# A scratch in device memory stored head by head instead of node by node, in a fused graph attention kernel

**Profiler page.** One profiled execution on the slowest core, in us unless ns is written; L12 is line 12 of the kernel. 1 busy time (PEld: TensorE's weight loads), 2 busy tenths in 40 slices (PEclk: granted clock), 3 DMA queues, 4 the chain that ended last, 5 costly groups with the idle time before them and its releaser, 6 DMA issues.

```text
span 398.7 us, 10363 instructions
## 1 busy us (share of the span) xinstructions
PE 352.5 (88%) x2840; PEld 336.6 (84%) x2840; DVE 347.7 (87%) x928; ACT 322.4 (81%) x1187; POOL 280.1 (70%) x309
## 2 busy tenths in 40 slices
PE   0048679999999999999999999999999999999944
PEld 0038569999999999999999999999999999988932
DVE  0977769999999999999999999999999988777742
ACT  1002779899999999999999999999999899999431
POOL 2722488888878686868788787878787878786500
PEclk9999989999999999999999999999999999999985
DMA  8914537354535364544445555342343342321111
GB/s 232 292 41 103 99 92 136 75 138 79 137 89 151 69 137 98 140 97 116 109 108 133 104 123 108 76 95 83 90 90 80 82 78 72 80 68 39 42 53 53
DMA packets 46696, 40.77 MB, mean 102 GB/s; under 512 B 11952, under 2 KB 38192, under 8 KB 46640
## 3 DMA queue, kind: packets, MB, share of 16 engines
q1 hardware_dynamic: 46352, 39.60, 41.4%
q10 hardware_dynamic: 288, 0.52, 0.7%
HBM read 31.59 MB, written 8.52 MB: 101 GB/s over the span
## 4 chain that ended last, share of the span: by engine, by line
PE 80%; DVE 5%; ACT 4%; DMA 4%; issue 4%; SPq 1%; POOL 1%; DVEq 0%; ACTq 0%; POOLq 0%
PE p_xl L466 16%; PE p_xl L486 14%; PE p_o L502 14%; PE p_o L436 8%; PE p_xl L511 7%; PE p_xl L419 7%; PE p_turn L429 6%; PE p_hT L494 3%; PE p_o L446 2%; DMA a_scr<-xl 2%; DMA arow<-in_L_gnn_W_dram 1%; ACT z L342 1%; ACT e L370 1%; DMA arow<-a_scr 1%; PE p_o L455 1%
## 5 line engine op out<-in xcount | busy, mean ns | idle before, releaser
L309 POOL TENSOR_TENSOR h1T_lo<-h1T,h1T_hi 128x512 fp32r<-128x512 f32 x64 | 82.2, 1284 | 62.5 <-DVE h1T_hi L594 62.5
L299 POOL TENSOR_TENSOR zpre<-arow,maskT 128x512 f32<-128x512 f32 x64 | 90.8, 1419 | 18.6 <-DMA arow<-a_scr 18.5
L370 ACT ACTIVATE e<-z,minus_top 128x128 f32<-128x128 f32 x256 | 99.6, 403 | 0.0
L342 ACT ACTIVATE z<-zpre,xl 128x128 f32<-128x128 f32 x256 | 81.5, 399 | 3.6 <-POOL zpre L299 3.5
L502 PE MATMUL p_o<-probT,xl 128*128 128x128 f32 x512 | 68.9, 278 | 3.2 <-ACT probT L350 3.2
L466 PE MATMUL p_xl<-w_hi,h1T_hi 128*128 128x258 f32 x256 | 69.8, 304 | 1.0 <-DVE xl L602 0.5
L288 POOL TENSOR_TENSOR prob<-e,rden 128x512 f32<-128x512 f32 x64 | 67.1, 1049 | 0.0
L502 PEld LDWEIGHTS p_o<-probT,xl 128*128 128x128 f32 x512 | 62.9, 193 | 4.3 <-ACT probT L350 4.3
L466 PE MATMUL p_xl<-w_lo,h1T_hi 128*128 128x258 f32 x256 | 64.4, 282 | 0.0
L486 PE MATMUL p_xl<-w_hi,hT_hi 128*128 128x260 f32 x256 | 54.4, 294 | 6.4 <-DVE xl L617 6.3
L393 ACT ACTIVATE elu_exp<-p_o,minus_one 128x512 f32<-128x512 f32 x64 | 43.9, 686 | 17.4 <-PE p_o L502 17.2
(11 more groups left out here) (80 smaller groups left out, 836.3 us busy)
## 6 DMA issues: line engine op xcount, KB each, us to landing
arow<-a_scr SPq DMA_DIRECT2D x64, 256.0 KB, 4.2
xs<-in_x_dram SPq DMA_DIRECT2D x16, 512.0 KB, 6.1
out_dram<-result SPq DMA_DIRECT2D x64, 128.0 KB, 3.3
adj_raw<-in_adj_dram SPq DMA_DIRECT2D x16, 256.0 KB, 4.9
a_scr<-xl SPq DMA_DIRECT2D x64, 2.0 KB, 2.6
arow<-in_L_gnn_W_dram SPq DMA_DIRECT2D x4, 128.0 KB, 5.9
w<-in_L_gnn_W_dram SPq DMA_DIRECT2D x1, 512.0 KB, 6.8
zpre<-in_L_gnn_att_src_dram ACTq DMA_DIRECT2D x1, 256.0 KB, 4.7
```

Source lines behind the costliest of these rows:

```text
L299: pool.tensor_tensor(slots(zpre[:, q]), arow[:, b % 4].rearrange("p (s a) -> p a s", a=4), maskT[:, g % MS, c].unsqueeze(1).to_broadcast([ ...
L309: pool.tensor_tensor(h1T_lo[:, q], h1T[:, q], h1T_hi[:, q].bitcast(fp32), ALU.subtract)\
L342: last = act.activation(z[:, q, its], zpre[:, q, its], ACT.Prelu, bias=xl[:, b % XS, 1, FEAT + a:FEAT + a + 1], alpha=SLOPE)
L370: last = act.activation(e[:, q, its], z[:, q, its], ACT.Exp, bias=minus_top[:, q, a:a + 1], accum_out=den[:, q, a:a + 1])
```

**Old kernel.**

| | before |
|---|---|
| time, median of 3 (lowest to highest) | 400.96 us (400.78 to 401.43) |
| profiled execution: time; span | 400.6 us; 398.7 us |
| mean granted TensorE clock | 0.979 |
| busy: PE, DVE, ACT, POOL | 88%, 87%, 81%, 70% of the span |
| DMA packets; under 512 B of them | 46696; 11952 |
| chain of waits: PE, DVE, ACT, DMA | 80%, 5%, 4%, 4% |
| chain of waits, scratch store; scratch load | 2%; 1% |
| PE's idle time that ended on another engine, 60 to 350 us | 0.9 us, 2 waits |
| scratch store, issue to landing, median | 2.6 us over the whole run |
| scratch load, issue to landing, median | 4.2 us over the whole run |

**Task.**

```python
h = jnp.maximum(_layernorm(x, axis=-1), 0.0)          # x: 64 x 128 x 256
# gat_layer(x, mask, W, a_src, a_dst, bias, concat), layer 1: H = 4, F = 128; layer 2: H = 1, F = 256
xl = (x @ W).reshape(B, N, H, F)
asrc = jnp.einsum('bnhf,hf->bnh', xl, a_src)
adst = jnp.einsum('bnhf,hf->bnh', xl, a_dst)
e = jax.nn.leaky_relu(asrc[:, :, None, :] + adst[:, None, :, :], NEG_SLOPE)
e = jnp.where(mask[..., None], e, NEG_INF)
attn = jax.nn.softmax(e, axis=1)
out = jnp.einsum('bsdh,bshf->bdhf', attn, xl)
# then: h = elu(layer 1); h = layer 2; x + h
```

**Patch.** The scratch has its two dimensions swapped: [64, 4, 128] in place of [64, 128, 4]. The store writes each node's 4 terms 512 bytes apart. The load still reads 512 values in the order in which they lie, so they arrive head by head, and GpSimd's addition reads them with step 1 instead of step 4.

```diff
-        a_scr = nc.dram_tensor("a_scr", [NB, N, H], fp32, kind="Internal").ap()
+        a_scr = nc.dram_tensor("a_scr", [NB, H, N], fp32, kind="Internal").ap()
...
-                    sp.dma_start(arow[:, b % 4], a_scr[b].rearrange("s a -> (s a)").partition_broadcast(128))\
+                    sp.dma_start(arow[:, b % 4], a_scr[b].rearrange("a s -> (a s)").partition_broadcast(128))\
                       .then_inc(S[f"arow_in{b % 4}"], 16)
                 b = t + 3
                 if graph(b):
                     wait(sp, "xl_ready", b + 1)
-                    sp.dma_start(a_scr[b], xl[:, b % XS, 0, FEAT:XW]).then_inc(S[f"acol_out{b % 4}"], 16)
+                    sp.dma_start(a_scr[b].rearrange("a s -> s a"), xl[:, b % XS, 0, FEAT:XW], allow_slow_non_contiguous=True)\
+                     .then_inc(S[f"acol_out{b % 4}"], 16)
...
-                    pool.tensor_tensor(slots(zpre[:, q]), arow[:, b % 4].rearrange("p (s a) -> p a s", a=4),
+                    pool.tensor_tensor(slots(zpre[:, q]), slots(arow[:, b % 4]),
                                        maskT[:, g % MS, c].unsqueeze(1).to_broadcast([128, 4, 128]), ALU.add)\
                         .then_inc(S["zpre_ready"], 1)
```

**After the run.** Change in run time: +107.8%.

The changed kernel takes 840.32 us (median of 4, 827.96 to 848.87) against 400.98 us for the kernel before beside it. The ratio is 2.0777, 95% interval 2.0551 to 2.1004; it goes by the two faster executions (827.96 and 838.54 us), the other two counting as slow runs, and by the medians it would be 2.096. The profiled execution of the changed kernel is the 848.87 us one, the slowest of the four, so its spans are a little longer than the median's.

What follows compares the result with a forecast made beforehand. TensorE was taken to bound the steady part. Fill round trips add 4.2 to 5.6 us; less at most about 1 us from the addition, and partly absorbed, that gave +4 us: 405 us, range 400.8 to 419.

Steps and rivals of the forecast that it cites:

- TensorE sets the pace before, so a shorter addition gains little: From 60 to 350 us TensorE waits only 0.9 us; GpSimd's addition, 0.15 to 0.35 us shorter, only lengthens idling there.
- at most about 1 us: In the fill, up to three shorter additions stand behind a load, so at most about 1 us comes back.
- The extra pieces cost 57 ns each on 16 engines, 1.4 us a store: In each scratch store, 384 more pieces at the mean packet time of 57 ns over 16 engines add 1.4 us.
- The steady part has a reserve of 2.5 us a step, and beyond it the queue sets the pace: In the steady part the queue waits 2.5 us a step for xl, hiding 1.4 us; growth over 2.5 us would show.
- The tail: Slow side: a store growing over 2.5 us costs time in the steady part; 0.3 us on 60 steps makes 18 us.
- In the fill three or four round trips add up, +4 us: In the fill, three to four store-to-load round trips in series add 4.2 to 5.6 us; net forecast +4 us.

Runs made afterwards that it cites:

- the run with the extra store: Kernel before plus the changed kernel's store (4-byte pieces, 4 bytes apart, head by head) into a buffer nothing reads, the load waiting for both: 904.49 us.

**Why the prediction was wrong.**

**Main cause.** The 2 KB store of the source terms to the scratch in device memory, written as 512 pieces of 4 bytes that lie next to each other in device memory, takes 11.7 us to land in place of 2.6. The queue of DMA issues waits for it before it issues the load and the next store, so a step of the pipeline takes 12.04 us in place of 5.09, 438 us over 63 steps. With that store alone put beside the kernel before, in a buffer that nothing reads, and the load made to wait for it too, the kernel took 904.5 us; with its pieces 64 bytes apart instead it took 403.6 us (one execution each, 400.4 and 399.3 us without it).

**TensorE sets the pace before, so a shorter addition gains little: right.** The addition fell from 1419 to 1159 ns, within the 0.15 to 0.35 us that was forecast. With only that part of the change made, the kernel took 398.1 us, 0.26% less than before (interval 0.10% to 0.42%). That fits the "at most about 1 us".

**The extra pieces cost 57 ns each on 16 engines, 1.4 us a store: the step that failed.** The price was taken from the mean packet's time on the DMA engines, and the store was to grow by 1.4 us. It grew by 9.1 us from issue to landing (2.6 to 11.7), and the way from the store to the load that waits for it from 3.3 us in the fill to 11.1. For the number of pieces the price was too high: with 512 pieces of 16 bytes in place of 128 the store landed after 2.9 us and the kernel took 399.9 us against 399.3. What the sum lacked is the time from a piece's packet to its landing. In the step that was looked at in the changed kernel, all but one of the packets have started 3.3 us after the store's issue; then the 16 engines start a single packet in 7 us, while the 16 increments that make the store count as landed come in one by one until 11.1 us after its issue. Where the load of x shares the step, the engines are busy meanwhile and the step is as long. The long wait needs pieces that are small and close together: 512 pieces of 4 bytes cost the kernel 4.3 us at 64 bytes from each other, 58 us at 16 bytes and 504 us at 4 bytes. The Trainium skill, in DMA: Bandwidth & Descriptors, under Specifications, says that transfers below 512 bytes make the engine do a read-modify-write. By size alone every one of these stores would be alike, and the measurements go from 0.6 to 504 us, so size alone does not decide. That neighbouring small writes are done one after another in the memory fits the increments that come one by one, but it is inferred: neither this nor a read-modify-write is shown, and what the store waits for stays open.

**The steady part has a reserve of 2.5 us a step, and beyond it the queue sets the pace: right as a condition, and too small as a price.** The reserve is the time in each step for which the queue waited for `xl` before it could store. The wait for the store grew by some 8 us, three times the reserve. The tail was priced with 0.3 us over the reserve, 18 us in all, and the range ended at 419 us; with 11.14 us from a store to its load, the same reasoning gives 11.5 us a step, and 12.04 was measured. The queue's serial wait carries about 5 of the 7 us by which a step grew: with the changed kernel's load issued one step later, so that two stores can be under way, it took 529.6 us, 7.01 us a step. The rest is not separated there, because the loads then also come later.

**In the fill three or four round trips add up, +4 us: it fits what another, quicker store did.** With a store of 4-byte pieces 64 bytes apart beside the old one, landing after 4.1 us, the kernel took 4.3 us longer, and TensorE still waited only 1.6 us from 60 to 350 us, so most of that lies outside the steady part (one execution). In the changed kernel the first addition came 8.7 us later, which is small beside the 438 us of the steps after it.

**What to carry to other kernels.**

The cost of this strided store was not in its bytes or its packets on the DMA engines: time such a store from issue to landing. Silence of the engines behind the last packet is a sign of it, but busy engines do not rule it out. Pieces of 16 bytes were cheap here side by side; if pieces of 4 bytes can't be avoided, give them distance (64 bytes was nearly free here), or let the consumer read with a stride, which cost 260 ns an addition on an engine that had time to spare. Before a transfer is made longer, work out how long its queue waits for something else in each step: that reserve, 2.5 us here, is what it may grow by. Waiting for it one step later can hide more (840 us fell to 530 here), but what depends on it then comes later too.

**What the runs showed that was not expected.**

- A store of 2 KB can take 11 to 12 us to land, in one step of the run with the extra store with all 16 DMA engines idle for 8.1 us of it. It also holds back what follows on the queue: results of 128 KB landed after 11.5 us instead of 3.3, though in the step shown their packets had started together with the store's.
- Spacing counts for more than the number of pieces or their order. At 4 bytes apart, head by head or node by node made little difference (904.5 and 889.0 us); at 16 bytes apart, 4-byte pieces cost 58 us where 16-byte pieces cost 0.6 us.
- VectorE's `hn` took 788 ns in the median before (60 to 350 us) and 515 ns when the addition read in order. It is the overlap that counts: before, the 29 that ran beside a GpSimd addition had a median of 1062 ns and the others 322; with the addition in order, 27 had 589 ns and the others 323. A shorter GpSimd operation shortened a VectorE one. The runs do not tell why.
